# Sums of squares and the maxima's product inside the V units of an attention block with eight cores

## The edit

The order of matmuls becomes a list of (unit, matmul) everywhere. NK stands between matmuls 16 and 17 of V0, NQ in the middle of V1 and NX in the middle of V2; V3 has nothing inside. In the first pair of the first sequence the order stays V0 early and NK, NQ, NX behind Q3, as whole units. A table gives each unit its bank: the other one than that of the open unit, or, when none is open, than that of the unit that ended last. A unit's number is now that of its end, and its place in its bank's queue is counted per bank.

```diff
@@ -50,28 +50,35 @@
 UNIT_COST = {"K": 4, "Q": 4, "V": 1.3, "NK": 2, "NQ": 2, "NX": 1, "BC": 1, "RL": 1, "M": 4, "E": 4, "O": 4}
 
 
-def pair_units(s, p):
-    names = ["K0", "Q0", "K1", "Q1", "K2", "Q2", "K3", "Q3", "V0", "NK0", "NQ0", "V1", "NX0", "V2", "V3", "BC0"]
-    return [(nm[:-1], s, p, int(nm[-1])) for nm in names]
+def whole(us):
+    return [(u, j) for u in us for j in range(UNIT_MM[u[0]])]
+
+
+def pair_items(s, p):
+
+
+    items = []
+    for i in range(4):
+        items += whole([("K", s, p, i), ("Q", s, p, i)])
+    for i, inner in enumerate(["NK", "NQ", "NX", None]):
+        v = whole([("V", s, p, i)])
+        items += v[:16] + (whole([(inner, s, p, 0)]) if inner else []) + v[16:]
+    return items + whole([("BC", s, p, 0)])
 
 
 def plan(s):
 
     if s == 0:
-        before = []
-        names = ["K0", "Q0", "V0", "K1", "Q1", "K2", "Q2", "K3", "Q3", "NK0", "NQ0", "NX0"]
-        for nm in names:
-            before.append((nm[:-1], s, 0, int(nm[-1])))
-        before.append(("BC", s, 0, 0))
+        names = ["K0", "Q0", "V0", "K1", "Q1", "K2", "Q2", "K3", "Q3", "NK0", "NQ0", "NX0", "BC0"]
+        before = whole([(nm[:-1], s, 0, int(nm[-1])) for nm in names])
     else:
-        before = pair_units(s, 0)
+        before = pair_items(s, 0)
     by_step = []
     for p in range(NPAIR - 1):
-        us = pair_units(s, p + 1)
+        items = pair_items(s, p + 1)
         if s == 0 and p == 0:
 
-            us = [("V", 0, 0, i) for i in range(1, 4)] + us + [("RL", 0, 0, i) for i in range(8)]
-        items = [(u, j) for u in us for j in range(UNIT_MM[u[0]])]
+            items = whole([("V", 0, 0, i) for i in range(1, 4)]) + items + whole([("RL", 0, 0, i) for i in range(8)])
         total = sum(UNIT_COST[u[0]] for u, j in items)
         width = [512 - 128 * max(0, kt - 4 * b) for b, kt in STEPS]
         chunks = [[] for _ in STEPS]
...
@@ -96,7 +103,7 @@
     by_step += own
     behind = [("O", s, 2, ec) for ec in range(4, 8)] + [("O", s, 3, ec) for ec in range(4)]
     behind += [("M", s, 1, 1)] + [("O", s, 3, ec) for ec in range(4, 8)] + [("E", s, 1, 1)]
-    return before, by_step, behind
+    return before, by_step, whole(behind)
 
 
 
...
@@ -108,18 +115,33 @@
 }
 
 PLAN = [plan(0), plan(1)]
+
+
 UID = {}
-for _s in range(2):
-    _b, _st, _h = PLAN[_s]
-    for _u in _b:
-        UID[_u] = len(UID)
-    for _c in _st:
-        for _u, _j in _c:
-            if _j == 0:
-                UID[_u] = len(UID)
-    for _u in _h:
-        UID[_u] = len(UID)
-NF = len(UID)
+BANK = {}
+NTH = {}
+
+
+def place_units():
+    count = [0, 0]
+    open_on = {}
+    last = 1
+    for s in range(2):
+        before, by_step, behind = PLAN[s]
+        for u, j in before + [m for chunk in by_step for m in chunk] + behind:
+            if j == 0:
+
+                BANK[u] = 1 - (list(open_on.values())[0] if open_on else last)
+                assert len(open_on) < 2
+                open_on[u] = BANK[u]
+                NTH[u] = count[BANK[u]]
+                count[BANK[u]] += 1
+            if j == UNIT_MM[u[0]] - 1:
+                last = open_on.pop(u)
+                UID[u] = len(UID)
+
+
+place_units()
 
 
 def ln_index(s, second, sp):
...
@@ -232,8 +254,8 @@
     psA = nc.alloc_psum_tensor("psA", [128, 1024], F32)
     psF = nc.alloc_psum_tensor("psF", [128, 1024], F32)
 
-    def fbank(uid):
-        return psF[:, 512 * (uid % 2):512 * (uid % 2) + 512]
+    def fbank(u):
+        return psF[:, 512 * BANK[u]:512 * BANK[u] + 512]
 
     def cbank(n):
         b = n % 3
...
@@ -354,7 +376,7 @@
 
 
     def wait_unit_out(eng, u):
-        eng.wait_ge(f_out[UID[u] % 2], UID[u] // 2 + 1)
+        eng.wait_ge(f_out[BANK[u]], NTH[u] + 1)
 
     def wait_unit_mm(eng, u):
         eng.wait_ge(f_mm, UID[u] + 1)
...
@@ -382,13 +404,13 @@
         def unit(u, j):
 
             kind, s, p, i = u
-            uid = UID[u]
-            ps = fbank(uid)
+            ps = fbank(u)
             n = s * NPAIR + p
             end = j == UNIT_MM[kind] - 1
             if j == 0:
-                if uid >= 2:
-                    pe.wait_ge(f_out[uid % 2], uid // 2)
+                if NTH[u] > 0:
+
+                    pe.wait_ge(f_out[BANK[u]], NTH[u])
                 if kind in ("K", "Q", "V"):
                     if i == 0:
                         pe.wait_ge(w_in[kind], 16 * (n + 1))
...
@@ -558,12 +580,11 @@
                 pe.wait_ge(l_var, 6)
             else:
                 pe.wait_ge(onesf_set, 1)
-            for u in before:
-                if s == 0:
+            for u, j in before:
+                if s == 0 and j == 0:
                     for kind, sp, h in SUMS_BEFORE.get((u[0], u[3]), []):
                         first_sums(kind, sp, h)
-                for j in range(UNIT_MM[u[0]]):
-                    unit(u, j)
+                unit(u, j)
             for it in range(NIT + 2):
                 if it < NIT:
                     scores(s, it)
...
@@ -575,13 +596,12 @@
                     values(s, it - 3)
                 if it >= 2 and STEPS[(it - 2) % NST][1] != 0:
                     values(s, it - 2)
-            for u in behind:
-                if u == ("O", s, 3, 4):
+            for u, j in behind:
+                if (u, j) == (("O", s, 3, 4), 0):
                     rail(s, 0, 0)
-                if u[0] == "E":
+                if u[0] == "E" and j == 0:
                     rail(s, 0, 1)
-                for j in range(UNIT_MM[u[0]]):
-                    unit(u, j)
+                unit(u, j)
 
             pe.wait_ge(d_cp, (s + 1) * NPAIR * 4)
             pe.wait_ge(n_cp, (s + 1) * NPAIR * 4)
```

More of the change, by code:

```diff
@@ L604, in tensor @@
                     if u == 0 and ec == 2:
-                        wait_unit_out(pe, behind[-1])
-                        wait_unit_out(pe, behind[-2])
+                        wait_unit_out(pe, ends(behind)[-1])
+                        wait_unit_out(pe, ends(behind)[-2])
                     for f in range(8):
@@ L650, in unit @@
             kind, s, p, i = u
-            uid = UID[u]
             if kind == "K":
                 wait_unit_mm(act, u)
-                act.copy(ks[slot(s, p)][:, 512 * i:512 * i + 512], fbank(uid)).then_inc(f_out[uid % 2], 1)
+                act.copy(ks[slot(s, p)][:, 512 * i:512 * i + 512], fbank(u)).then_inc(f_out[BANK[u]], 1)
             elif kind == "M":
-                mean_out((s, p, i), fbank(uid), f_out[uid % 2])
+                mean_out((s, p, i), fbank(u), f_out[BANK[u]])
         def bound(s, p):
@@ L720, in first_q_out @@
             wait_unit_mm(act, u)
-            act.copy(qs[slot(0, 0)][:, 512 * i:512 * i + 512], fbank(UID[u])).then_inc(f_out[UID[u] % 2], 1)
+            act.copy(qs[slot(0, 0)][:, 512 * i:512 * i + 512], fbank(u)).then_inc(f_out[BANK[u]], 1)
         def first_v_out():
@@ L726, in first_v_out @@
             vv = vs[slot(0, 0)][:, 0:1024].rearrange("p (t c) -> p t c", c=256)
-            pv = fbank(UID[u]).rearrange("p (t c) -> p t c", c=128)
+            pv = fbank(u).rearrange("p (t c) -> p t c", c=128)
             act.copy(vv[:, :, 0:64], pv[:, :, 0:64])
-            act.copy(vv[:, :, 192:256], pv[:, :, 64:128]).then_inc(f_out[UID[u] % 2], 1)
+            act.copy(vv[:, :, 192:256], pv[:, :, 64:128]).then_inc(f_out[BANK[u]], 1)
         act.wait_ge(crow_set, 1)
@@ L754, in scalar @@
             before, by_step, behind = PLAN[s]
-            for u in before:
+            for u in ends(before):
                 if u[0] == "BC":
@@ L776, in scalar @@
                 cast((s, 1, 1), c)
-            for u in behind:
+            for u in ends(behind):
                 unit(u)
@@ L834, in unit @@
             kind, s, p, i = u
-            uid = UID[u]
-            ps = fbank(uid)
-            out = f_out[uid % 2]
+            ps = fbank(u)
+            out = f_out[BANK[u]]
             n = s * NPAIR + p
@@ L951, in vector @@
                         den_reciprocal(bi, r)
-            for j, u in enumerate(behind):
+            for j, u in enumerate(ends(behind)):
                 if j < 4:
```

## What the kernel has to compute

```
x = x + attn(layernorm(x))       # x: 16 x 2048 x 1024, 16 heads of 64, causal softmax
x = x + ffn(layernorm(x))
# attn: q, k, v = einsum of x with w_q, w_k, w_v;  softmax(q k / 8 + mask) v;  projection w_o
# ffn:  y = rails @ rail_maker (64 rails of 16, 4 heads); z = y @ rail_up_proj
#       out = gelu(z) @ w_cproj.T   (16384 -> 1024)
```

## The kernel as it stood

| what | before |
|---|---|
| time, median of 3 runs | 3045.68 us (3044.88 to 3046.27) |
| the profiled execution: its time, its span | 3045.58 us, 3044.0 us |
| spans of the 8 cores | 3035.6 to 3044.0 us |
| granted TensorE clock of the cores | 0.992 to 0.994 |
| TensorE busy over the span | 2948.9 us (97%), 16000 matmuls |
| VectorE, ScalarE, GpSimd busy | 1459.2 us, 1417.1 us, 287.1 us |
| sum of squares (L413), mean of one matmul | 0.39 us |
| V copies (L846, L847), each | 0.42 us, 0.41 us |

### One profiled run, no edit

How to read it: one execution, slowest core, us unless ns; L and a number is a source line. 1 busy time by engine, 2 the same in 40 slices (tenths; PEclk the granted TensorE clock), 3 DMA queues, 4 the chain that set the end, 5 groups by cost and what they waited for, 6 DMA issues and landing times.

```text
span 3044.0 us, 44314 instructions; the slowest of 8 cores (3035.6 to 3044.0 us)
## 1 busy us (share of the span) xinstructions
PE 2948.9 (97%) x16000; PEld 1261.2 (41%) x16000; DVE 1459.2 (48%) x2412; ACT 1417.1 (47%) x1947; POOL 287.1 (9%) x307
## 2 busy tenths in 40 slices
PE   7899999999999999999999999998999999999999
PEld 3433433344444444444443443433444444444444
DVE  5465565673555533333336555557633333333333
ACT  4698898542232322222229899874322222222221
POOL 3233231000000000000022223200000000000000
PEclk9999999999999999999999999999999999999999
DMA  4976656202213200100180110011011001001002
GB/s 127 115 96 85 98 83 125 70 1 97 84 42 125 70 28 29 56 28 28 48 222 12 19 15 12 12 42 56 28 39 45 28 28 56 28 28 56 28 28 111
DMA packets 41556, 177.29 MB, mean 58 GB/s; under 512 B 4418, under 2 KB 4548, under 8 KB 35396
## 3 DMA queue, kind: packets, MB, share of 16 engines
q0 software_dynamic: 8560, 49.55, 12.2%
q1 hardware_dynamic: 32788, 124.90, 12.0%
HBM read 206.16 MB, written 53.48 MB: 85 GB/s over the span
## 4 chain that ended last, share of the span: by engine, by line
PE 91%; DVE 3%; issue 3%; ACT 2%; DMA 1%; POOL 0%; DVEq 0%; SPq 0%; POOLq 0%; ACTq 0%
PE psA L611 38%; PE psF L611 19%; PE psF L402 8%; PE psA L493 8%; PE psS L463 6%; PE psF L408 4%; PE psF L436 3%; PE psS L515 3%; DMA stg<-xt 1%; PE psS L542 1%; PE psF L530 1%; DVE vs L847 0%; PE psF L445 0%; DVE xbuf L878 0%; ACT dt L687 0%
## 5 line engine op out<-in xcount | busy, mean ns | idle before, releaser
L611 PE MATMUL psA<-hT,wff 128*128 128x512 bf16 x5472 | 1252.7, 379 | 0.0
L694 ACT ACTIVATE hT<-psS 128x2048 bf16<-128x2048 f32 x256 | 480.5, 1877 | 1265.2 <-PE psS L515 1265.1
L964 DVE TENSOR_TENSOR xbuf<-xbuf,psA 128x512 f32<-128x512 f32 x684 | 469.6, 687 | 718.4 <-PE psA L611 718.4
L611 PEld LDWEIGHTS psA<-hT,wff 128*128 128x128 bf16 x5472 | 521.5, 98 | 644.0 <-issue 38.1
L676 ACT ACTIVATE pt<-psS,bias 128x512 bf16<-128x512 f32 (+3 forms) x1280 | 712.6, 629 | 132.1 <-PE psS L463 119.9
L611 PE MATMUL psF<-hT,wff 128*128 128x512 bf16 x2720 | 643.4, 379 | 0.0
L964 DVE TENSOR_TENSOR xbuf<-xbuf,psF 128x512 f32<-128x512 f32 x340 | 233.5, 687 | 355.9 <-PE psF L611 355.9
L611 PEld LDWEIGHTS psF<-hT,wff 128*128 128x128 bf16 x2720 | 259.2, 98 | 320.2 <-issue 19.0
L493 PE MATMUL psA<-pt,vs 128*128 128x512 bf16 (+3 forms) x1280 | 336.6, 353 | 24.1 <-DVE pt L889 11.9
L463 PE MATMUL psS<-qs,ks 64*128 64x512 bf16 (+3 forms) x1280 | 232.4, 359 | 6.1 <-ACT pt L676 5.9
L902 DVE RECIPROCAL dt<-dt 128x128 f32<-128x128 f32 x256 | 231.9, 931 | 9.4 <-ACT dt L687 8.9
(11 more groups left out here) (82 smaller groups left out, 1187.3 us busy)
## 6 DMA issues: line engine op xcount, KB each, us to landing
wff<-wcpb SPq DMA_DIRECT2D x32, 2048.0 KB, 8.7
wcpb<-wcp POOLq DMA_DIRECT2D x16, 2048.0 KB, 19.5
xbuf<-xt SPq DMA_DIRECT2D x16, 1024.0 KB, 14.1
stg<-xt SPq DMA_DIRECT2D x64, 256.0 KB, 4.0
y<-xbuf SPq DMA_DIRECT2D x64, 256.0 KB, 2.4
wk<-wqkv POOLq DMA_DIRECT2D x16, 256.0 KB, 4.3
wq<-wqkv POOLq DMA_DIRECT2D x16, 256.0 KB, 5.5
wv<-wqkv POOLq DMA_DIRECT2D x16, 256.0 KB, 4.2
```

The costliest lines, as they stand in the source:

```text
L611: mm = pe.matmul(cbank(u * NCH + ec), wff_of(s, g)[:, 1024 * ec + 128 * f:1024 * ec + 128 * f + 128], hT[u % 2][:, 512 * f:512 * f + 512], ...
L694: act.activation(hT[u % 2][:, 2048 * h:2048 * h + 2048], psS[:], AF.Gelu).then_inc(gelu, 1)
L964: dve.tensor_add(xx, xx, cbank(u * NCH + ec)).then_inc(c_add, 1)
```

## Forecast, written ahead of the run

TensorE was taken to bound the attention stage; 12.3 us (V2) plus 5.0 us (NQ), less 3 us for ScalarE, gave 3045.7 - 14 = 3031.5 us, with 8 in 10 between 3025 and 3041 us.

## Measured

Change in run time: -0.49%.

| what | before | after |
|---|---|---|
| time, median of 22 runs each | 3046.17 us | 3031.91 us |
| ratio after to before, 95% interval | | 0.9951 (0.9942 to 0.9961) |
| mean span of one core, over all executions with spans on record | 3040.6 us | 3023.6 us |
| mean of the eight spans of the profiled execution | 3040.5 us | 3024.7 us |
| TensorE busy in the profiled execution | 2948.9 us | 2949.7 us |

A forecast was written before the change was run, and what follows sets the result against it.

The forecast's parts named there:

- TensorE bounds the attention stage: Attention stage: TensorE busy 220.7 of 230 us, ScalarE 208.8; bank waits of some 17.3 us, not all coming back.
- The term for V2: V2 waits on V1's bank with only NX between; removing this saves 12.3 us, listed in 14 gaps.
- The term for NQ: NQ waits for the copy of V0 with only NK between; removing this saves 5.0 us, listed in 15 gaps.
- The 3 us taken off: Attention score matmuls: a denser TensorE waits more often for nearly-as-busy ScalarE, giving back 3 us.
- The danger named as strongest: NK waits about 1.5 us in each of 16 pairs for GpSimd's K3 square: 24 us lost, 3055 us; slower: 0.06.
- the bound of BC: BC gets 48 matmuls behind NX, not 64; room enough, with one 1.6 us wait for the bound listed before.

The follow-up runs named there:

- E0: Not a run: a unit of the kernel, done inside an open O unit at the end of attention; its variance is computed on VectorE.

## Review

### Why the prediction was right

The main cause: a V unit is 32 matmuls into one of two banks, and VectorE copies it out in two parts. Before the change the third V unit of a pair (V2) stood on the bank of the second (V1), with only the tiny unit NX between them, and waited for the copies. With NX put inside V2, on the other bank, this wait is gone. With NX alone put inside, the seven pairs of the second sequence that can be measured to 0.1 or 0.2 us take 384.0 us, against 390.8 us before and 384.3 us with the whole change. This is 0.96 us a pair, 13.4 us if each of the 14 pairs that show the wait gives as much; the mean span of a core fell by 14.5 us in that run (with 1.7 us of another part of the change, below, in it) and by 17.0 us with the whole change.

The prediction was a fall of 12.3 us (V2) and 5.0 us (NQ), less 3 us for ScalarE, from 3045.7 to 3031.5 us (worked out exactly the sum is 3031.4 us). The measured 3031.9 us met it, and the mechanism of the largest term holds. That it met it to 0.4 us is luck: by the runs below, NQ's 5.0 us came to nothing, the 3 us for ScalarE were not lost, 1.7 us were left out and V2 was put 1.1 us too low, and these errors cancel.

- That TensorE bounds the attention stage and that its waits at the banks come back in time was right. With the order of the change kept and only the banks put back to strict alternation by starts, three V units in each pair wait for the V before them, 37.8 us in 45 listed gaps, and the time is 3074.6 us. So the order of matmuls alone brings nothing; what counts is what stands between two users of a bank. The Trainium skill, Perfetto Trace Analysis, section Optimizing Tensor Performance, says that independent matmul groups should go round the banks so that the copy out of one overlaps the next group. By that rule, the traces agree and add a condition: the banks before did alternate, and V2 waited 0.88 us a pair all the same, because the unit between, NX, was over in 0.2 us and the copies out of V1 take 0.42 and 0.41 us.
- The term for V2, 12.3 us, was taken slightly too small: it is the listed idle time, 0.88 us in each of 14 pairs. From NX to the next V matmul it was 1.08 us and is 0.13 us, so 0.95 us came back for each. A fifteenth pair, the second of the first sequence, had no such wait (0.24 us from NX to V2 before). 13.4 us stand in the place of 12.3.
- The term for NQ, 5.0 us, did not come through. NQ, the sums of squares of the queries, waited for the copies of V0 with only NK, the sums of squares of the keys, between. That wait is gone, but NK now ends in the step in which VectorE also has to copy out the numerators of a block. VectorE takes NK's maximum first, and the values of the next block wait 0.66 us a pair, a wait that the kernel before shows once at most (9.2 us in 14 gaps after). With NK and NQ alone put inside, the seven pairs take 391.0 us, 0.2 us more than before: the two cancel. With the numerator copy put ahead of NK's maximum they take 381.4 us, so this wait costs 0.41 us a pair, 5.0 us of the mean span. The forecast looked at what NK waits for, and not at what waits behind NK on its reader's engine.
- The 3 us taken off because a denser TensorE would meet ScalarE more often are not there. The waits of score matmuls for ScalarE are 5.9 us before, 5.9 us with NX alone inside, and 4.2 us after the whole change. They came back to 5.9 us when VectorE's new wait was removed, and took 0.23 us of the 0.63 us a pair that this freed.
- The danger named as strongest, NK waiting about 1.5 us in each of 16 pairs for the square of K3 on GpSimd, did not come up in any of the 15 pairs in which NK moved. The one such wait, 0.3 us, is in the first pair, which keeps its order, and is there before too; the bound of BC is waited for once with 1.6 us as before.
- A term was missing: the numbers by ends. Before, a reader waited for a count that went by starts of units, and the variance of E0, a unit done inside an open O unit, waited for the end of O. With the old order and only the new table and numbers the mean span fell by 1.7 us, and the part behind the last pair of each sequence shortened by 1.0 and 0.9 us (means of the eight cores: 110.7 to 109.7 us and 110.6 to 109.7 us). No run has the numbers without the table; that the table has no part in it is argued from the timeline.

In sum, by these sizes: 13.4 us of V2, 1.7 us of the numbers, 0.37 us a pair of NQ (384.0 - 381.4 us over seven pairs) against 0.41 us a pair of the new wait, near zero: 15 us. The mean of the eight spans in the two traced executions fell by 15.8 us, the mean span over all executions by 17.0 us and the time of the slowest core by 14.3 us. The difference between these measures stays open. It is smaller than the spread of the first sequence, whose first seven pairs take 404.1 to 412.8 us on the eight cores before and 399.2 to 407.1 us after.

### What to carry to other kernels

Alternating banks did not hide a copy here where the unit between two users of a bank was shorter (0.2 us) than the copies (0.42 and 0.41 us). Put the short units inside the long ones and let them take the other bank, and look at the time between two users of a bank, not at the alternation. When a unit moves to another step, look at its reader's engine too: what stands behind the reader in that engine's order (here the copy out of psA) is delayed by it. And where units can lie inside each other, a counter of ends must be waited for by numbers in order of ends, or readers wait silently for the outer one.

### What the runs showed of the hardware

A listed wait is neither a lower nor an upper bound of what its removal brings: 0.88 us listed gave 0.96 us a pair, and 0.66 us listed gave 0.41 us, since a wait for the next engine took part of it. One stretch of attention repeats within 0.2 us from core to core in seven of the eight traces (384.2 to 384.3 us on the eight cores of the changed kernel; in the eighth one core is 0.5 us longer), while the spans of the same cores differ by 12 us (3018.0 to 3029.6 us), and the ratio of times is known to 0.001, 3 us. So such a stretch tells apart some tenths of a us where the time of the slowest core can't tell apart 3 us. Much of the spread comes from stops of TensorE at the same few matmuls of the first sequence, 2.3 to 6.5 us at one value matmul of the first pair on the eight cores before, with no releaser in the profile.
